# Four edge tiles weighed by one VectorE operation in a graph layer's weighted sum

## The chip, the cores and the metric

One core of a Trainium2 chip runs the whole program. The metric is the device time of one execution in microseconds; the number quoted for a kernel is the median of its runs. The engines are named as in the profile: PE (TensorE, its weight loads as PEld), DVE (VectorE), ACT (ScalarE), POOL (GpSimd) and SP (SyncE, whose DMA queue is SPq).

## The reference

The program is a network of four layers over 3125 nodes of 256 features; each layer is a graph layer and a feed-forward layer, both added to the nodes. The graph has 53125 edges, sorted by destination. The stage in question is the end of the second graph layer, an attention over incoming edges with 8 heads of 32 features:

```python
h = (x @ W.T).reshape(n, H, D)
...
h_src = h[src]
...
attn = ex / jnp.maximum(denom[dst], 1e-10)
out = jax.ops.segment_sum(h_src * attn[..., None], dst, num_segments=n)
return out.reshape(n, H * D) + bias
```

Each edge's row of 256 features is weighed, head by head, with that edge's attention, and the weighed rows are summed by destination node.

## The kernel before, in words

The edges are laid out in 416 tiles (ET) of 128 edges, one edge to a partition. An earlier step has gathered the source rows and kept them in device memory as `kept`, 104 groups of four tiles (Q = 4). `weighted_sum` (L1373) then does, for each tile t:

- SP loads a group of four tiles into one of six buffers `rows` (L1391). From the seventh group on it waits until the group six earlier is weighed (L1390). The same queue also writes zeros into the table `counts` for a later stage (L1396), one piece behind every fourth load for the first 100 groups.
- DVE weighs one tile: 256 features times 8 weights, each weight broadcast over its head's 32 features, into one of four buffers `part` (`weigh`, L1444 to L1451). A buffer is free again once TensorE has summed the tile four before (L1446).
- ACT makes the tile's one-hot matrix from the local destination numbers by two activations: Abs of the difference (L1430) into one of two buffers, and Relu of one minus that (L1434) into one of four. The Relu waits for its own Abs (L1433) and for the tile four before to be summed (L1432).
- PE multiplies the weighed rows by the one-hot, in two halves, into one of four PSUM banks (L1414). It waits for the one-hot, for the add of the tile four before, and for the weighing (L1409 to L1412).
- DVE adds the bank into the accumulator `g.acct`, which holds all nodes turned (features on partitions), at the tile's first destination node (L1463). That column comes from registers, which DVE reloads every 32 tiles (L1456). Each add waits for the one before it.

DVE's order is written out by hand: it starts with two weighs (L1452), and then the loop gives weigh t + 2 and add t in turn (L1454 to L1464). Ahead of them it negates the destination numbers (L1439) and clears the accumulator (L1440). POOL meanwhile adds the layer's bias to the nodes, 25 operations (L1403), and then issues 236 indirect DMAs (`place_weights`, L1404, recorded at L143) that fill a table for a later stage. When all adds are done, PE turns the accumulator back (L1421) and DVE adds it to the nodes (L1468). The end of the stage is a barrier of all engines (recorded at L2856).

Of the kernel before, what the change touches and what calls it, by code (L numbers as in the profile page):

```python
# [6 lines left out]
ALU, ACT, AX = mybir.AluOpType, mybir.ActivationFunctionType, mybir.AxisListType  # L7
P = 128
NODES, D = 3125, 256
# [5 lines left out]
ET = 416  # L15
U = 16
H = U // 2
Q = 4
# [118 lines left out]
def place_weights(nc, g, pool, lo, hi):  # L137

    for t in range(lo, hi):
        half = g.weights_in[t // 32 % 2]  # L140
        if t % 32 == 0 and t >= 64:
            pool.wait_ge(half, 16 * 32 * (t // 64))
        nc.gpsimd.indirect_dma_start(g.weights, bass.IndirectOffsetOnAxis(ap=g.share_cell[:, t:t + 1].bitcast(U32), axis=0),  # L143
                                     g.shares[:, t:t + 1], None).then_inc(half, 16)
# [729 lines left out]
HEADS, HD = 8, 32  # L874
# [219 lines left out]
def edge_scores(nc, g, hs, a, attr_parts, w_rows, htable, kept, alpha, dst_chunks, ids):  # L1094

    with ExitStack() as stack:
# [81 lines left out]
        def _(dve):  # L1178
            nc.vector.memset(edge_attr[:, :, :], 1.0).then_inc(ones_set, 1)

            def build(t):
                if t % Q == 0:
                    dve.wait_ge(attrs[t // Q % PARTS], 64 * (t // U + 1))
                if t >= 4:
                    dve.wait_ge(looked, t - 3)
                nc.vector.tensor_tensor(onehot_t[:, t % 4, :, :], dst[:, t // Q % PARTS, t % Q * P:(t % Q + 1) * P].unsqueeze(1).to_broadcast([P, 2, P]),  # L1186
                                        ids[:, t, :].unsqueeze(2).to_broadcast([P, 2, P]), ALU.is_equal).then_inc(hot, 1)

            def use(t):
                dve.wait_ge(looked, t + 1)  # L1190
                dve.wait_ge(relued, t + 1)
                if t >= 4:
                    dve.wait_ge(reduced, t - 3)
                nc.vector.tensor_tensor(mix[:, t % 4, :], g.ps[4 + t % 4][:, 0:D], enc[:, t % 4, :], ALU.mult).then_inc(mixed, 1)  # L1194
                dve.wait_ge(gathered[t % U], 16 * (t // U + 1))
                nc.vector.tensor_tensor(base_score[:, t:t + 1, :], g.ps[4 + t % 4][:, D:D + HEADS].unsqueeze(1),
                                        rows[:, t % U, 0:HEADS].unsqueeze(1), ALU.add).then_inc(based, 1)

            def reduce(t):
                dve.wait_ge(mixed, t + 1)  # L1200
                nc.vector.tensor_reduce(alpha[:, t:t + 1, :], mix[:, t % 4, :].rearrange("p (o h d) -> p o h d", o=1, d=HD),
                                        AX.X, ALU.add).then_inc(reduced, 1)
            LAG = 2
            for t in range(LAG):
                build(t)
            for t in range(ET):
                if t + LAG < ET:
                    build(t + LAG)
                use(t)
# [160 lines left out]
RG = 6  # L1370


def weighted_sum(nc, g, kept, weight, bias):  # L1373

    with ExitStack() as stack:
        sem = lambda n: nc.alloc_semaphore(g.tag + "w_" + n)
        sb = lambda n, s, d=F32: stack.enter_context(nc.sbuf_tensor(g.tag + "w_" + n, s, d))
        loaded = [sem(f"loaded{k}") for k in range(RG)]
        weighed, summed, added, cleared, negated, far, hot, blank, zeroed, biased, turned, raised = (sem(n) for n in (
            "weighed", "summed", "added", "cleared", "negated", "far", "hot", "blank", "counts_zeroed", "biased", "turned", "raised"))  # L1380
        rows, part = sb("rows", [P, RG, Q, D]), sb("part", [P, 4, D])
        onehot, dist, minus_local = sb("onehot", [P, 4, P]), sb("dist", [P, 2, P]), sb("minus_local", [P, ET])
        no_edges = sb("no_edges", [P, CELLS], BF16)
        block = stack.enter_context(nc.Block(g.tag + "weighted_sum"))

        @block.sync
        def _(sp):
            for k in range(ET // Q):
                if k >= RG:
                    sp.wait_ge(weighed, Q * (k - RG + 1))  # L1390
                sp.dma_start(rows[:, k % RG, :, :], kept[k]).then_inc(loaded[k % RG], 16)  # L1391
                if k % 4 == 3 and k // 4 < ST:
                    if k == 3:
                        sp.wait_ge(blank, 1)
                    c = k // 4
                    sp.dma_start(g.counts[c * P * CELLS:(c + 1) * P * CELLS, :].rearrange("(p n) o -> p (n o)", p=P), no_edges[:, :]).then_inc(zeroed, 16)  # L1396
            sp.wait_ge(zeroed, 16 * ST)

        @block.gpsimd
        def _(pool):  # L1400
            nc.gpsimd.memset(no_edges[:, :], 0.0).then_inc(blank, 1)
            for t in range(ST):
                nc.gpsimd.tensor_tensor(g.x[:, t, :], g.x[:, t, :], bias[:, :], ALU.add).then_inc(biased, 1)  # L1403
            place_weights(nc, g, pool, PLACED[1], ET)  # L1404

        @block.tensor
        def _(pe):
            for t in range(ET):
                pe.wait_ge(hot, t + 1)  # L1409
                if t >= 4:  # L1410
                    pe.wait_ge(added, t - 3)
                pe.wait_ge(weighed, t + 1)  # L1412
                for c in range(2):
                    last = nc.tensor.matmul(g.ps[t % 4][:, c * P:(c + 1) * P], part[:, t % 4, c * P:(c + 1) * P], onehot[:, t % 4, :], start=True, stop=True)  # L1414
                last.then_inc(summed, 1)
            pe.wait_ge(added, ET)
            for t in range(ST):
                if t >= 4:
                    pe.wait_ge(raised, t - 3)
                for c in range(2):  # L1420
                    last = nc.tensor.transpose(g.ps[4 + t % 4][:, c * P:(c + 1) * P], g.acct[:, c, t * P:(t + 1) * P], g.ident[:, :])  # L1421
                last.then_inc(turned, 1)

        @block.scalar
        def _(act):
            act.wait_ge(negated, 1)
            for t in range(ET):
                if t >= 2:
                    act.wait_ge(hot, t - 1)
                nc.scalar.activation(dist[:, t % 2, :], g.iota[:, 0:P], ACT.Abs, bias=minus_local[:, t:t + 1]).then_inc(far, 1)  # L1430
                if t >= 4:
                    act.wait_ge(summed, t - 3)  # L1432
                act.wait_ge(far, t + 1)  # L1433
                nc.scalar.activation(onehot[:, t % 4, :], dist[:, t % 2, :], ACT.Relu, bias=g.ones[:, 0:1], scale=-1.0).then_inc(hot, 1)  # L1434

        @block.vector
        def _(dve):
            base = [nc.vector.alloc_register(g.tag + f"base{u}") for u in range(REGS)]
            nc.vector.tensor_scalar(minus_local[:, :], g.local[:, 0:ET], -1.0, None, ALU.mult).then_inc(negated, 1)  # L1439
            nc.vector.memset(g.acct[:, :, :], 0.0).then_inc(cleared, 1)  # L1440
            dve.wait_ge(cleared, 1)
            LAG = 2

            def weigh(t):  # L1444
                if t >= 4:
                    dve.wait_ge(summed, t - 3)  # L1446
                if t % Q == 0:
                    dve.wait_ge(loaded[t // Q % RG], 16 * (t // Q // RG + 1))
                nc.vector.tensor_tensor(part[:, t % 4, :].rearrange("p (h d) -> p h d", d=HD),  # L1449
                                        rows[:, t // Q % RG, t % Q, :].rearrange("p (h d) -> p h d", d=HD),  # L1450
                                        weight[:, t, :].unsqueeze(2).to_broadcast([P, HEADS, HD]), ALU.mult).then_inc(weighed, 1)  # L1451
            for t in range(LAG):  # L1452
                weigh(t)
            for t in range(ET):  # L1454
                if t % REGS == 0:
                    nc.vector.reg_load(base, g.dstc[0:1, t:t + REGS])  # L1456
                if t + LAG < ET:
                    weigh(t + LAG)
                b = nc.vector.snap(base[t % REGS], min_val=0, max_val=ROWS - P)
                dve.wait_ge(summed, t + 1)  # L1460
                if t:
                    dve.wait_ge(added, t)
                nc.vector.tensor_tensor(g.acct[:, :, ds(b, P)], g.acct[:, :, ds(b, P)],  # L1463
                                        g.ps[t % 4][:, 0:D].rearrange("p (c n) -> p c n", c=2), ALU.add).then_inc(added, 1)  # L1464
            dve.wait_ge(biased, ST)
            for t in range(ST):
                dve.wait_ge(turned, t + 1)
                nc.vector.tensor_tensor(g.x[:, t, :], g.x[:, t, :], g.ps[4 + t % 4][:, 0:D], ALU.add).then_inc(raised, 1)  # L1468
            dve.wait_ge(raised, ST)
# [1440 lines left out]
```

## Time and profile before

| | |
|---|---|
| median of 3 runs | 4032.21 us (4030.41 to 4032.54) |
| the profiled execution | 4030.48 us |
| its span in the profile | 4028.8 us |
| busy share of the span: PE, DVE, ACT, POOL | 79%, 49%, 30%, 51% |
| the weighing, L1449 | 416 operations, 180.0 us, 433 ns mean |
| the one-hots, L1430 and L1434 | 416 each, 160.8 and 167.0 us |
| the add, L1463 | 416 operations, 175.3 us, 421 ns mean |

The span is counted from the first to the last recorded instruction; the execution's own time is 1.68 us longer. The busy shares are averages over all eight stages; what the change is worth is read from its own stage, which lies at 1633 to 1987 us of the span. In a timeline row the first number is the start and the second the length, and the bracket says how long the engine was idle before it and what released it; rows of the same kind that follow each other are merged, with their count behind the x.

### The profile page before, as it was taken

How to read it: one execution, taken by the hardware profiler on the slowest of the kernel's cores; microseconds unless marked ns; L12 is line 12 of the kernel's file. 1: busy time of each engine (PE TensorE's matmuls, PEld its weight loads, DVE VectorE, ACT ScalarE, POOL GpSimd, SP SyncE). 2: the span in 40 equal slices, each digit the busy share in tenths (PEclk: the TensorE clock that was granted, in tenths of full speed). 3: DMA queues.
4: the chain of work that ended last, by engine and by line, in shares of the span. 5: the costliest groups of instructions: out<-in, count | busy, mean ns of one | idle time of the engine just before them, and what ended most of it. 6: DMA issues, size and time to landing. Idle time of an engine off the chain costs nothing. (4 is left out here: it accounts for less than half of the span.)

```text
span 4028.8 us, 50884 instructions
## 1 busy us (share of the span) xinstructions
PE 3198.5 (79%) x14825; PEld 2223.8 (55%) x14825; DVE 1957.4 (49%) x5016; ACT 1217.9 (30%) x3052; POOL 2038.0 (51%) x2054
## 2 busy tenths in 40 slices
PE   3778775988999991688859939995598397989796
PEld 2666664865555550566536615563375243478685
DVE  6655557726888889999722230005343602120201
ACT  3555542222222220688611100002121201032231
POOL 4777764754777767677456537755443300000221
PEclk9887777989999995799979969997799698988898
DMA  5555551006999870677443255524121353330212
GB/s 174 184 185 184 176 188 40 1 14 184 265 263 263 262 231 0 196 240 242 132 123 95 63 175 150 153 66 156 32 65 53 126 173 123 105 107 1 66 37 82
DMA packets 276990, 541.38 MB, mean 134 GB/s; under 512 B 60941, under 2 KB 185690, under 8 KB 276088
## 3 DMA queue, kind: packets, MB, share of 16 engines
q1 hardware_dynamic: 198456, 394.99, 29.8%
q0 software_dynamic: 78272, 143.18, 13.3%
q8 instruction: 130, 2.13, 0.2%
q14 instruction: 132, 1.08, 0.1%
HBM read 369.53 MB, written 168.47 MB: 134 GB/s over the span
## 5 line engine op out<-in xcount | busy, mean ns | idle before, releaser
L143 POOL DMA_INDIRECT edge_weights<-shares,share_cell x416 | 467.1, 1123 | 126.7 <-issue 126.7
L1117 POOL DMA_INDIRECT layer_gnn_s_rows<-gat_rows,src_cols x416 | 401.1, 964 | 193.1 <-issue 117.5
L1165 PE MATMUL bank<-layer_gnn_h_nodes,layer_gnn_s_onehot_t 128*128 x1664 | 483.4, 413 | 0.9 <-DVE layer_gnn_s_onehot_t L1186 0.2
L495 POOL DMA_INDIRECT layer_gnn_sum_rows<-xn_rows,src_cols x416 | 419.2, 1008 | 126.7 <-issue 75.2
L133 POOL DMA_INDIRECT edge_counts<-repeats,count_cell x416 | 418.8, 1007 | 126.4 <-issue 126.4
L554 PE MATMUL bank<-layer_gnn_sum_onehot,layer_gnn_sum_rows 128*128 128x128 f32 x1664 | 319.0, 342 | 104.5 <-DMA layer_gnn_sum_rows<-xn_rows,src_cols 91.2
L554 PEld LDWEIGHTS bank<-layer_gnn_sum_onehot,layer_gnn_sum_rows 128*128 128x128 f32 x1664 | 271.8, 241 | 155.5 <-issue 95.0
L1414 PE MATMUL bank<-layer_gnn_w_onehot,layer_gnn_w_part 128*128 128x128 f32 x1664 | 291.9, 305 | 48.4 <-DVE layer_gnn_w_part L1449 28.5
L1165 PEld LDWEIGHTS bank<-layer_gnn_h_nodes,layer_gnn_s_onehot_t 128*128 128x128 f32 x1664 | 282.8, 189 | 79.4 <-issue 3.8
L2514 PE MATMUL bank<-layer_gnn_b_weights,xn_nodes 128*128 128x400 f32 x768 | 261.3, 503 | 66.7 <-DMA layer_gnn_b_weights<-edge_weights 66.7
L1414 PEld LDWEIGHTS bank<-layer_gnn_w_onehot,layer_gnn_w_part 128*128 128x128 f32 x1664 | 224.9, 198 | 115.6 <-ACT layer_gnn_w_onehot L1434 80.4
L1175 ACT ACTIVATE layer_gnn_s_enc<-bank 128x256 f32<-128x256 f32 x416 | 159.9, 384 | 399.5 <-PE bank L1158 394.7
L670 DVE TENSOR_TENSOR edge_sums_turned<-edge_sums_turned,bank 128x256 f32 x416 | 174.6, 420 | 212.8 <-PE bank L554 191.2
L2660 PE MATMUL bank<-layer_gnn_gcn_sum_counts,layer_gnn_parts 128*128 128x512 bf16 x1050 | 233.0, 386 | 39.7 <-DMA layer_gnn_gcn_sum_counts<-edge_counts 39.7
L2514 PEld LDWEIGHTS bank<-layer_gnn_b_weights,xn_nodes 128*128 128x128 f32 x768 | 147.2, 192 | 180.4 <-DMA layer_gnn_b_weights<-edge_weights 67.1
L568 ACT ACTIVATE layer_gnn_sum_onehot<-layer_gnn_sum_dist,ones 128x128 f32<-128x128 f32 x416 | 167.0, 401 | 253.4 <-PE bank L554 234.6
L1194 DVE TENSOR_TENSOR layer_gnn_s_mix<-bank,layer_gnn_s_enc 128x256 f32<-128x256 f32 x416 | 176.8, 425 | 69.2 <-PE bank L1165 10.8
L2660 PEld LDWEIGHTS bank<-layer_gnn_gcn_sum_counts,layer_gnn_parts 128*128 128x128 bf16 x1050 | 103.9, 99 | 167.7 <-DMA layer_gnn_gcn_sum_counts<-edge_counts 40.1
L1449 DVE TENSOR_TENSOR layer_gnn_w_part<-layer_gnn_w_rows,layer_gnn_alpha 128x256 f32<-128x256 f32 x416 | 180.0, 433 | 22.0 <-PE bank L1414 17.5
L2581 DVE TENSOR_TENSOR x_nodes<-x_nodes,bank 128x256 f32<-128x256 f32 x25 | 10.5, 421 | 357.4 <-PE bank L2566 357.4
L1434 ACT ACTIVATE layer_gnn_w_onehot<-layer_gnn_w_dist,ones 128x128 f32<-128x128 f32 x416 | 167.0, 402 | 46.0 <-PE bank L1414 8.5
L1430 ACT ACTIVATE layer_gnn_w_dist<-iota_row,layer_gnn_w_minus_local 128x128 f32<-128x128 f32 x416 | 160.8, 387 | 63.2 <-DVE layer_gnn_w_minus_local L1439 63.2
(603 smaller groups left out, 5678.8 us busy)
## 6 DMA issues: line engine op xcount, KB each, us to landing
kept_rows<-layer_gnn_s_rows SPq DMA_DIRECT2D x104, 512.0 KB, 4.3
layer_gnn_w_rows<-kept_rows SPq DMA_DIRECT2D x104, 512.0 KB, 4.4
edge_weights<-layer_gnn_sum_zeros SPq DMA_DIRECT2D x56, 800.0 KB
layer_gnn_b_weights<-edge_weights SPq DMA_DIRECT2D x56, 800.0 KB, 4.6
layer_gnn_gcn_sum_counts<-edge_counts SPq DMA_DIRECT2D x50, 896.0 KB, 4.6
layer_gnn_s_dst_across<-in_dst_row SPq DMA_DIRECT2D x104, 256.0 KB
edge_counts<-layer_gnn_w_no_edges SPq DMA_DIRECT2D x25, 896.0 KB
layer_ffn_e_w<-in_l1f_w SPq DMA_DIRECT2D x16, 1024.0 KB
```

The lines of the kernel that those rows point to most:

```text
L133: nc.gpsimd.indirect_dma_start(g.counts, bass.IndirectOffsetOnAxis(ap=g.cell[:, t:t + 1].bitcast(U32), axis=0), g.repeats[:, t:t + 1], Non ...
L143: nc.gpsimd.indirect_dma_start(g.weights, bass.IndirectOffsetOnAxis(ap=g.share_cell[:, t:t + 1].bitcast(U32), axis=0), g.shares[:, t:t + 1 ...
L495: nc.gpsimd.indirect_dma_start(rows[:, t % U, :], None, table, bass.IndirectOffsetOnAxis(ap=g.srcc[:, t:t + 1].bitcast(U32), axis=0)).then ...
L554: last = nc.tensor.matmul(sums(t)[:, c * P:(c + 1) * P], rows[:, t % U, c * P:(c + 1) * P], onehot[:, t % 4, :], start=True, stop=True)
L670: nc.vector.tensor_tensor(g.acct[:, :, ds(b, P)], g.acct[:, :, ds(b, P)], sums(t).rearrange("p (c n) -> p c n", c=2), ALU.add).then_inc(ad ...
L1117: nc.gpsimd.indirect_dma_start(rows[:, t % U, :], None, htable, bass.IndirectOffsetOnAxis(ap=g.srcc[:, t:t + 1].bitcast(U32), axis=0)).the ...
L1165: last = nc.tensor.matmul(g.ps[4 + t % 4][:, 0:D + HEADS], onehot_t[:, t % 4, k, :], hflat[:, ds(w * AW + (k * AW + HEADS), D + HEADS)], s ...
L1194: nc.vector.tensor_tensor(mix[:, t % 4, :], g.ps[4 + t % 4][:, 0:D], enc[:, t % 4, :], ALU.mult).then_inc(mixed, 1)
L1414: last = nc.tensor.matmul(g.ps[t % 4][:, c * P:(c + 1) * P], part[:, t % 4, c * P:(c + 1) * P], onehot[:, t % 4, :], start=True, stop=True)
L1449: nc.vector.tensor_tensor(part[:, t % 4, :].rearrange("p (h d) -> p h d", d=HD), rows[:, t // Q % RG, t % Q, :].rearrange("p (h d) -> p h ...
L2514: last = nc.tensor.matmul(g.ps[4 * c + j][:, 0:w], rows, weights[:, i % S, j * w:(j + 1) * w], start=(s == 0), stop=(s == WT - 1))
L2660: last = nc.tensor.matmul(g.ps[b][:, :], parts[:, k, s * P:(s + 1) * P], counts[:, s % S, b * 512:(b + 1) * 512], start=(s == 0 and k == 0 ...
```

## The change

One DVE operation now weighs the four tiles of a group, 1024 elements per partition with 32 weights, each broadcast over 32 features. `part` holds two groups of four tiles in place of four tiles. The semaphore `weighed` counts groups, so SP's and PE's waits are written for groups. A weigh waits until all tiles of the group two before are summed. DVE starts with one weigh, and then gives weigh k + 1 ahead of the add of tile 4k + 1.

```diff
-        rows, part = sb("rows", [P, RG, Q, D]), sb("part", [P, 4, D])
+        rows, part = sb("rows", [P, RG, Q, D]), sb("part", [P, 2, Q, D])
...
-                    sp.wait_ge(weighed, Q * (k - RG + 1))
+                    sp.wait_ge(weighed, k - RG + 1)
...
-                pe.wait_ge(weighed, t + 1)
+                pe.wait_ge(weighed, t // Q + 1)
                 for c in range(2):
-                    last = nc.tensor.matmul(g.ps[t % 4][:, c * P:(c + 1) * P], part[:, t % 4, c * P:(c + 1) * P], onehot[:, t % 4, :], start=True, stop=True)
+                    last = nc.tensor.matmul(g.ps[t % 4][:, c * P:(c + 1) * P], part[:, t // Q % 2, t % Q, c * P:(c + 1) * P], onehot[:, t % 4, :], start=True, stop=True)
...
-            LAG = 2
-
-            def weigh(t):
-                if t >= 4:
-                    dve.wait_ge(summed, t - 3)
-                if t % Q == 0:
-                    dve.wait_ge(loaded[t // Q % RG], 16 * (t // Q // RG + 1))
-                nc.vector.tensor_tensor(part[:, t % 4, :].rearrange("p (h d) -> p h d", d=HD),
-                                        rows[:, t // Q % RG, t % Q, :].rearrange("p (h d) -> p h d", d=HD),
-                                        weight[:, t, :].unsqueeze(2).to_broadcast([P, HEADS, HD]), ALU.mult).then_inc(weighed, 1)
-            for t in range(LAG):
-                weigh(t)
+
+            def weigh(k):
+                if k >= 2:
+                    dve.wait_ge(summed, Q * (k - 1))
+                dve.wait_ge(loaded[k % RG], 16 * (k // RG + 1))
+                nc.vector.tensor_tensor(part[:, k % 2, :, :].rearrange("p t (h d) -> p (t h) d", d=HD),
+                                        rows[:, k % RG, :, :].rearrange("p t (h d) -> p (t h) d", d=HD),
+                                        weight[:, Q * k:Q * (k + 1), :].rearrange("p t h -> p (t h)").unsqueeze(2).to_broadcast([P, Q * HEADS, HD]),
+                                        ALU.mult).then_inc(weighed, 1)
+            weigh(0)
             for t in range(ET):
                 if t % REGS == 0:
                     nc.vector.reg_load(base, g.dstc[0:1, t:t + REGS])
-                if t + LAG < ET:
-                    weigh(t + LAG)
+                if t % Q == 1 and t // Q + 1 < ET // Q:
+                    weigh(t // Q + 1)
```

## Rows read from the trace of the kernel before

**Rows 1.** By stretch: busy us (count) of PE, PEld, DVE, ACT, POOL; clock; DMA.

```profile
1645.62:1657.87 12.25, 10.40 (x57) 8.48 (x57) 12.16 (x29) 9.71 (x28) 11.79 (x15) 0.86 0.62 208
1657.87:1972.82 314.95, 280.29 (x1604) 215.14 (x1603) 285.95 (x803) 276.05 (x795) 236.15 (x235) 0.97 0.73 227
...
1981.80:1986.67 4.87, 0.00 (x0) 0.00 (x0) 0.00 (x0) 0.00 (x0) 0.00 (x1) 0.69 0.00 0
```

**Rows 2.** Timeline of ScalarE, 1700 to 1712 us.

```profile
1703.10 0.40 ACT L1434 ACTIVATE layer_gnn_w_onehot<-layer_gnn_w_dist,ones 128x128 f32<-128x128 f32 x1
1703.41 0.39 ACT L1430 ACTIVATE layer_gnn_w_dist<-iota_row,layer_gnn_w_minus_local 128x128 f32<-128x128 f32 x1
1703.89 0.40 ACT L1434 ACTIVATE layer_gnn_w_onehot<-layer_gnn_w_dist,ones 128x128 f32<-128x128 f32 x1
...
1711.75 0.40 ACT L1434 ACTIVATE layer_gnn_w_onehot<-layer_gnn_w_dist,ones 128x128 f32<-128x128 f32 x1
```

**Rows 3.** Waits of ScalarE, 1640 to 1980 us: total, times, longest.

```profile
ACT layer_gnn_w_onehot L1434 <- PE bank L1414: 8.5, 11, 5.7
```

**Rows 4.** Timeline of VectorE in mid-stage, and one register load.

```profile
1671.92 0.42 DVE L1449 TENSOR_TENSOR layer_gnn_w_part<-layer_gnn_w_rows,layer_gnn_alpha 128x256 f32<-128x256 f32 x1 [1.72 <-issue]
...
1703.20 0.43 DVE L1449 TENSOR_TENSOR layer_gnn_w_part<-layer_gnn_w_rows,layer_gnn_alpha 128x256 f32<-128x256 f32 x1
1703.54 0.43 DVE L1463 TENSOR_TENSOR edge_sums_turned<-edge_sums_turned,bank 128x256 f32 x1
1703.87 0.43 DVE L1449 TENSOR_TENSOR layer_gnn_w_part<-layer_gnn_w_rows,layer_gnn_alpha 128x256 f32<-128x256 f32 x1
```

**Rows 5.** Groups of VectorE by shape: count, busy us, mean ns, idle before.

```profile
L1449 DVE TENSOR_TENSOR layer_gnn_w_part<-layer_gnn_w_rows,layer_gnn_alpha 128x256 f32<-128x256 f32 x416 | 180.0, 433 | 22.0 <-PE bank L1414 17.5 <-issue 4.4
...
L1721 DVE TENSOR_TENSOR x_nodes<-x_nodes,edge_sums 128x1024 f32<-128x1024 f32 x6 | 7.3, 1225 | 19.2 <-DMA edge_sums<-layer_ffn_sw_back 19.2
...
L1363 DVE TENSOR_TENSOR layer_gnn_score_t<-layer_gnn_score_t,layer_gnn_bwd 128x512 f32<-128x512 f32 x6 | 4.2, 692 | 0.2
```

**Rows 6.** Timeline of all engines at the stage's opening.

```profile
1643.54 1.56 DVE L1449 TENSOR_TENSOR layer_gnn_w_part<-layer_gnn_w_rows,layer_gnn_alpha 128x256 f32<-128x256 f32 x2
...
1644.39 2.06 PE L1414 MATMUL bank<-layer_gnn_w_onehot,layer_gnn_w_part 128*128 128x128 f32 x8 [12.43 <-DVE layer_gnn_w_part L1449]
1645.62 0.40 ACT L1434 ACTIVATE layer_gnn_w_onehot<-layer_gnn_w_dist,ones 128x128 f32<-128x128 f32 x1 [5.71 <-PE bank L1414]
...
1646.91 0.62 DVE L1449 TENSOR_TENSOR layer_gnn_w_part<-layer_gnn_w_rows,layer_gnn_alpha 128x256 f32<-128x256 f32 x1
...
1647.78 0.61 DVE L1449 TENSOR_TENSOR layer_gnn_w_part<-layer_gnn_w_rows,layer_gnn_alpha 128x256 f32<-128x256 f32 x1
```

**Rows 7.** Timeline of POOL, and its indirect DMAs of this stage as a group.

```profile
1643.24 0.72 POOL L1403 TENSOR_TENSOR x_nodes<-x_nodes,layer_gnn_bias 128x256 f32<-128x256 f32 x1
...
1644.79 0.90 POOL L1403 TENSOR_TENSOR x_nodes<-x_nodes,layer_gnn_bias 128x256 f32<-128x256 f32 x1
...
1655.03 0.91 POOL L1403 TENSOR_TENSOR x_nodes<-x_nodes,layer_gnn_bias 128x256 f32<-128x256 f32 x1
...
1964.27 1.08 POOL L143 DMA_INDIRECT edge_weights<-shares,share_cell  x1 [0.30 <-issue]
...
L143 POOL DMA_INDIRECT edge_weights<-shares,share_cell x236 | 237.6, 1007 | 71.8 <-issue 71.8
...
L143 POOL DMA_INDIRECT edge_weights<-shares,share_cell x236: 965/972/1227, 1656.1 to 1964.3; - x118
```

**Rows 8.** Timeline of all engines at the stage's end.

```profile
1970.77 0.52 PEld L1414 LDWEIGHTS bank<-layer_gnn_w_onehot,layer_gnn_w_part 128*128 128x128 f32 x4 [0.27 <-ACT layer_gnn_w_onehot L1434]
...
1971.10 0.40 ACT L1434 ACTIVATE layer_gnn_w_onehot<-layer_gnn_w_dist,ones 128x128 f32<-128x128 f32 x1
...
1971.62 0.42 DVE L1463 TENSOR_TENSOR edge_sums_turned<-edge_sums_turned,bank 128x256 f32 x1 [0.36 <-PE bank L1414]
```

**Rows 9.** SP's row loads (L1391), time from issue to landing.

```profile
DMA to landing us min/median/max: 3.5/4.4/9.3
```

## The prediction

> **What bounds the kernel now.** The change touches one stage of eight, the weighted sum of the second graph layer, so I read that stage alone. First the table by stretch: between the first full tile and the last add it takes 12.25 + 314.95 us, some 8% of the span, and VectorE and TensorE both look nearly full there, VectorE 285.95 of 314.95 us [rows 1]. Busy time doesn't say who sets the pace, so next the timeline of ScalarE. Per tile it runs one Abs (L1430) and one Relu (L1434) that needs that Abs. From the Relu at 1703.10 to the one at 1711.75 are 11 tiles, 0.786 us each, with no gap marked: Abs to Relu takes 0.48 us, Relu to the next Abs 0.31 [rows 2]. The waits of ScalarE confirm it: TensorE held it up for 8.5 us in the whole stage, 5.7 of them once, at the start [rows 3]. Then VectorE's own pace: where it is behind and catching up, a weigh follows an add after 0.33 us and an add a weigh after 0.34, so a tile costs it 0.67 us, less than ScalarE's 0.786 [rows 4]. **ScalarE's two activations per tile set the time of this stage; VectorE has 0.12 us a tile to spare**, in which it also works off its pauses for register loads (t % 32 == 0, 1.72 us idle beside the load in the one shown; there are 13 loads) [rows 4].
>
> How much could ScalarE still gain? From the fifth Relu (1645.62) [rows 6] to the last (1971.10) [rows 8] are 411 steps; at 0.786 us they are 323.2 us, and they took 325.5. So 2.3 us are lost to all waits on TensorE and VectorE after the opening, and no change of VectorE's work in this stage can give back more than that unless ScalarE's pace changes, which this change leaves alone.
>
> **The change part by part.**
> *The weighing.* 416 operations of 256 elements go, 104 of 1024 elements come. Groups of this trace give the price: 256 elements 0.433 us mean (0.42 undisturbed), 512 elements 0.692, 1024 elements 1.225 [rows 5]. The last is an f32 operation with two SBUF operands like the new one; I take 1.22 us. In issue time four old weighs are 4 x 0.33 = 1.33 us, and the new one about 1.22 - 0.09 = 1.13 (the next operation starts 0.09 before the recorded end of one, 0.42 against 0.33). VectorE saves 0.2 us a group, 104 x 0.2 = 21 us, off the path: it only waits longer for TensorE. Worth at the end: nothing, the cover being ScalarE's 3.15 us per group against VectorE's 1.13 + 4 x 0.33 = 2.45.
>
> *The coarser waits.* Weigh k+1 stands behind the add of tile 4k, and its new wait (all tiles of group k-1 summed) has been passed by then. Behind it queue the adds of tiles 4k+1 to 4k+4, and TensorE waits for it at tile 4k+4. At the stage's end TensorE starts a tile at 1970.77 and VectorE's add starts at 1971.62, 0.85 later [rows 8]. So the wide weigh starts 0.85 + 0.33 = 1.18 after TensorE began tile 4k and ends at 2.40; TensorE wants it at 4 x 0.786 = 3.15. It is in time by some 0.7 us. The adds of tiles 4k+1 to 4k+3 wait behind the weigh and are all issued by 2.31 + 3 x 0.33 = 3.3, before the add of tile 4k+4 can start (3.15 + 0.85 = 4.0), so TensorE's four banks come free in time. A register load of some 2 us now stands ahead of the add of tile 32m, three tiles before a weigh is wanted; before, a weigh stood right behind it. Cost zero, on ScalarE's four one-hot buffers as cover.
>
> *The row loads on SP's queue.* They are released by one wide weigh in place of the fourth small one, six groups ahead as before, some 19 us; a load lands in 4.4 us, 9.3 at most [rows 9]. Zero.
>
> *The opening.* This is the one place where the path sees the change: ScalarE has four one-hots ready and waits until tile 0 is summed, and tile 0 now waits for a weigh of four tiles. Before, two weighs took 1.56 us from 1643.54, TensorE started at 1644.39, ScalarE went on at 1645.62 [rows 6]. The weighs are slow here because POOL adds the bias meanwhile (its own operations last 0.90 us beside them, 0.72 alone) [rows 7]. The wide weigh is bounded by 1.22 us (undisturbed) and 4 x 0.78 = 3.12; the nearest row is a weigh beside POOL in steady state, 0.62 against 0.42 [rows 6], so 1.22 + 4 x 0.2 = 2.0 us. The first weigh took 0.78, so ScalarE goes on 1.2 us later (0.4 to 2.3).
> Then, until POOL's adds end at 1655.94 [rows 7], the old kernel ran at 0.87 us a tile, weigh to weigh [rows 6]. The new one takes per group 2.0 - 0.09 for the weigh and 4 x 0.33 for the adds, 3.23 us against ScalarE's 3.15: it loses 0.1 in each of three groups, where the old one lost 1.2 us up to 1657.87 (28 activations, 14 steps, would take 11.0 of the 12.25 from 1645.62 [rows 1]). Sum up to there: +1.2 + 0.3 - 1.2 = +0.3. Later the old kernel lost 2.3 - 1.2 = 1.1 us; I take half of it, 0.6, as gained, since the register loads still hold up the adds. **Net: -0.3 us.** Bounds: with the weigh at 1.22 and nothing lost, 0.4 - 2.3 = -1.9; with 3.12 through POOL's adds a group takes 3.03 + 1.32 = 4.35 us, 1.2 more than ScalarE's, twice before POOL's adds end, and with no later gain that is 2.3 + 2 x 1.2 - 1.2 = +3.5.
>
> The sum stands against the profiled execution, 4030.48 us: 4030.2. The median of the runs is 1.73 above that execution, so **4031.9 us** is the prediction.
>
> **The rivals.**
> 1. *VectorE was the bound, and the fixed cost saved is time saved.* Then the 21 us come off: 4032.2 - 21 = 4011. For it: VectorE's 91% busy [rows 1]. Against it: ScalarE's unbroken 0.786 us. 3 in 100.
> The Trainium skill ("VectorE: DVE Perf Modes", the errata section) says that SBUF operations pay a fixed latency per instruction, so that few large tiles beat many small ones; by that rule alone the stage would shrink with VectorE's work. The rows agree on the operations: 312 fewer at about 0.066 us each is the 21 us.
> 2. *The wide weigh comes too late for each group (slower).* Place: TensorE's wait at tile 4k+4. It decides when the weigh lasts over some 1.9 us throughout, since then VectorE's group (weigh and four adds) exceeds 3.15. With the price beside POOL's adds for the worse case, 4 x 0.61 = 2.44, a group is 2.35 + 1.32 = 3.67, and 104 x 0.52 = 54 us go: 4086. For it: four tiles now hang on one operation. Against it: beside POOL's indirect DMAs a weigh took 0.42 to 0.43, no more than alone [rows 4]. 3 in 100.
> 3. *POOL's queue becomes the end.* Its last indirect DMA starts at 1964.27, ends about 1965.4, and the stage's computing ends at 1981.80 [rows 1, 7]: 16 us of cover. If each wide weigh held back a descriptor for its full length, POOL would gain 104 x 1.22 = 127 us, and 127 - 16 = 111 would show: 4143. The DMAs average 1.007 us here, 0.965 at least: 10 us over 236 in all, with more VectorE time beside them than the new kernel has [rows 7]. 2 in 100.
> The Trainium skill ("SBUF — State Buffer", the section on two separate sides) warns of VectorE operations that lock POOL out of its descriptor writing; that rule speaks against longer operations. In these rows the DMAs hardly feel the weighs, and the page ties the trap to two-port modes.
> 4. *The wide form costs as much per tile as before.* 4 x 0.33 = 1.33 still hides: 4032. 1 in 100.
>
> **How the numbers follow.** The forecast has 91 in 100. About 0.2% (8 us) is what a measurement of this kernel can tell from no change, and the forecast with its bounds lies inside, as does rival 4: same 0.92; faster 0.03 (rival 1); slower 0.05 (rivals 2, 3). The range takes the bounds -1.9 and +3.5 about 4032.2, and 2.1 us to either side, the spread of the three runs: 4028 to 4038. The rivals stay outside it.
>
> **What the changed profile would show.** ScalarE's step still 0.786 us; VectorE busy some 50 us less in the stage, the weigh 104 times at 1.22 us, waiting for TensorE at the adds; ScalarE's first Relu after the opening 1.2 us later; the stage's last add within 2 us of where it was. Wrong would be: weighs over 1.9 us in mid-stage, TensorE waiting for the weigh every fourth tile, a ScalarE step other than 0.786, or POOL's last DMA later than VectorE's last operation.

## The result and the profile after

The changed kernel takes **4083.4 us** in the median of 6 runs (4082.0 to 4086.7) against 4033.6 for the kernel before (6 runs, 4030.4 to 4036.6): 1.0124 times as long, 95% interval 1.0111 to 1.0137. It was forecast at 4031.9, within 4028 to 4038. The profiled execution took 4082.0 us, its span is 4080.1.

The groups of the stage, in the window from 1630 to 2050 us (count, busy us, mean ns, then the idle time ahead of them and what ended it):

```profile
L143 POOL DMA_INDIRECT edge_weights<-shares,share_cell x236 | 293.2, 1242 | 71.8 <-issue 71.8
L1414 PE MATMUL bank<-layer_gnn_w_onehot,layer_gnn_w_part 128*128 128x128 f32 x1664 | 247.2, 302 | 135.9 <-DVE layer_gnn_w_part L1447 132.2 <-ACT layer_gnn_w_onehot L1434 3.4
...
L1461 DVE TENSOR_TENSOR edge_sums_turned<-edge_sums_turned,bank 128x256 f32 x416 | 174.8, 420 | 87.9 <-DVE edge_sums_turned L1461 43.5 <-issue 24.4 <-PE bank L1414 20.0
L1434 ACT ACTIVATE layer_gnn_w_onehot<-layer_gnn_w_dist,ones 128x128 f32<-128x128 f32 x416 | 167.1, 402 | 87.7 <-PE bank L1414 58.6 <-ACT layer_gnn_w_dist L1430 0.4
...
L1447 DVE TENSOR_TENSOR layer_gnn_w_part<-layer_gnn_w_rows,layer_gnn_alpha 128x1024 f32<-128x1024 f32 x104 | 127.9, 1230 | 0.1
```

The weigh does what it was costed at: 104 operations, 1.23 us, 127.9 us in place of 180.0 [rows 5]. Three other lines have changed. The adds (L1461) last 420 ns as before, but VectorE now stands idle ahead of them, 43.5 us of it for the add just before. And POOL's indirect DMAs last 1.242 us in the mean in place of 1.007 [rows 7], 55.6 us more in all. TensorE (L1414) waits 132.2 us for the weigh; its line before had 28.5:

```profile
L1414 PE MATMUL bank<-layer_gnn_w_onehot,layer_gnn_w_part 128*128 128x128 f32 x1664 | 291.9, 305 | 48.4 <-DVE layer_gnn_w_part L1449 28.5 <-ACT layer_gnn_w_onehot L1434 3.3
```

**The adds.** The timeline of VectorE in mid-stage:

```profile
1750.87 1.22 DVE L1447 TENSOR_TENSOR layer_gnn_w_part<-layer_gnn_w_rows,layer_gnn_alpha 128x1024 f32<-128x1024 f32 x1
1752.01 0.41 DVE L1461 TENSOR_TENSOR edge_sums_turned<-edge_sums_turned,bank 128x256 f32 x1
1752.62 0.42 DVE L1461 TENSOR_TENSOR edge_sums_turned<-edge_sums_turned,bank 128x256 f32 x1 [0.20 <-DVE edge_sums_turned L1461]
1753.24 0.42 DVE L1461 TENSOR_TENSOR edge_sums_turned<-edge_sums_turned,bank 128x256 f32 x1 [0.20 <-DVE edge_sums_turned L1461]
1753.86 0.42 DVE L1461 TENSOR_TENSOR edge_sums_turned<-edge_sums_turned,bank 128x256 f32 x1 [0.20 <-PE bank L1414]
1754.20 1.22 DVE L1447 TENSOR_TENSOR layer_gnn_w_part<-layer_gnn_w_rows,layer_gnn_alpha 128x1024 f32<-128x1024 f32 x1
...
1759.00 0.42 DVE L1461 TENSOR_TENSOR edge_sums_turned<-edge_sums_turned,bank 128x256 f32 x1 [2.01 <-issue]
```

From add to add it is 0.62 us, not the 0.33 that stood between an add and a weigh [rows 4]. Each add waits until the one before it is done (the kernel's wait on `added`), and that takes 0.20 us beyond the recorded end. Before, a weigh filled the gap. A group now costs VectorE 1754.20 - 1750.87 = 3.33 us, more than ScalarE's 3.15. With that, nothing makes up for the register loads any more (2.01 us idle in the last row; 24.4 us over 12 of them). That makes about 104 x 0.18 + 24 = 43 us, and VectorE ends its part of the stage 45.1 us later, counted from the stage's first POOL operation: 393.9 us in place of 348.8.

**POOL.** Its timeline in the same stretch, to be laid beside the weighs at 1750.87 and 1754.20:

```profile
1751.18 1.75 POOL L143 DMA_INDIRECT edge_weights<-shares,share_cell  x1 [0.30 <-issue]
1753.23 0.97 POOL L143 DMA_INDIRECT edge_weights<-shares,share_cell  x1 [0.30 <-issue]
1754.51 1.75 POOL L143 DMA_INDIRECT edge_weights<-shares,share_cell  x1 [0.31 <-issue]
```

A DMA that starts while a weigh runs lasts until 0.84 us after the weigh's recorded end (1752.09 to 1752.93); one that starts beside the adds, which have one input in PSUM, takes 0.97. A held DMA, a free one and their gaps make 3.33 us, just one group. So POOL falls into step with VectorE, and every second DMA is held up by 0.78 us until a register load breaks the step: 83 of the 236 last over 1.1 us.

The Trainium skill ("SBUF — State Buffer", the section on who interferes with whom) says that where VectorE and GpSimd contend, whichever issues first gets the ports that they share for its whole instruction, and the other is blocked. The rows agree where the weigh starts first, and not where the DMA does: with two accumulators (below) a weigh that started 0.13 us into a DMA ran its 1.22 us, and the DMA its 0.97. The section has an operation with two inputs in SBUF contend with a GpSimd instruction that reads SBUF, but infers that it does not stop descriptor writing. Here such an operation holds the DMA, and the rows decide; which part of the DMA waits, they don't tell.

**The end of the stage.** The engines' drains at the end of the block (POOL's is recorded from when its queue gets there; its end is the start plus the length), first of the kernel before:

```profile
L1375 POOLq DRAIN  x1: 36070/36070/36070, 1949.3 to 1949.3; - x1
...
L1375 DVEq DRAIN  x1: 17/17/17, 1982.0 to 1982.0; - x1
```

and of the changed one:

```profile
L1375 POOLq DRAIN  x1: 38288/38288/38288, 2002.0 to 2002.0; - x1
...
L1375 DVEq DRAIN  x1: 17/17/17, 2024.3 to 2024.3; - x1
```

POOL's drain ended at 1985.4 before, 20 us behind its last DMA and **3.4 us behind VectorE: POOL already ended this stage**. Now it ends at 2040.3, 16 us behind VectorE. The waits of VectorE in the stage show both: the adds' gaps, and 17.6 us until the next stage. Before, that last wait was 4.9 us (second fence).

```profile
DVE edge_sums_turned L1461 <- DVE edge_sums_turned L1461: 43.5, 216, 0.6
DVE edge_sums_turned L1461 <- issue: 24.4, 12, 2.3
DVE edge_sums_turned L1461 <- PE bank L1414: 20.0, 85, 1.5
DVE ln_stats L1861 <- PEq L2854: 17.6, 1, 17.6
```

```profile
DVE ln_stats L1863 <- PEq L2856: 4.9, 1, 4.9
```

POOL's chain adds up: 55.6 us for the DMAs, 1.6 for the bias operations (21.2 us against 19.6), 0.6 for the drain, 57.8 in all; the stage is 57.7 us longer (411.1 against 353.4). The span grew by 51.3: the stage began 2.9 us earlier in this execution, and what follows it took 3.6 us less, 3.5 of them in the last graph layer. That the last graph layer is some 3 us shorter is so in every kernel here that is built from the changed one; why was not looked into.

### The profile page after: what moved, and what is told of

Read it like the earlier page. It is cut to its first block and busy times, and to the rows that moved or that the text cites. A ratio compares the mean times of both kernels' runs of the same rounds, so it can differ in the third digit from the quotient of the medians.

```text
span 4080.1 us, 50571 instructions
## 1 busy us (share of the span) xinstructions
PE 3153.4 (77%) x14825; PEld 2222.3 (54%) x14825; DVE 1943.8 (48%) x4704; ACT 1217.6 (30%) x3052; POOL 2099.3 (51%) x2054
## 5 line engine op out<-in xcount | busy, mean ns | idle before, releaser
L143 POOL DMA_INDIRECT edge_weights<-shares,share_cell x416 | 522.7, 1256 | 126.6 <-issue 126.6
L495 POOL DMA_INDIRECT layer_gnn_sum_rows<-xn_rows,src_cols x416 | 422.2, 1015 | 126.7 <-issue 76.7
L1414 PE MATMUL bank<-layer_gnn_w_onehot,layer_gnn_w_part 128*128 128x128 f32 x1664 | 247.2, 302 | 135.9 <-DVE layer_gnn_w_part L1447 132.2
L1414 PEld LDWEIGHTS bank<-layer_gnn_w_onehot,layer_gnn_w_part 128*128 128x128 f32 x1664 | 222.3, 208 | 161.0 <-ACT layer_gnn_w_onehot L1434 100.3
L670 DVE TENSOR_TENSOR edge_sums_turned<-edge_sums_turned,bank 128x256 f32 x416 | 174.6, 420 | 212.5 <-PE bank L554 194.7
L1461 DVE TENSOR_TENSOR edge_sums_turned<-edge_sums_turned,bank 128x256 f32 x416 | 174.8, 420 | 87.9 <-DVE edge_sums_turned L1461 43.5
```

The lines of the kernel that those rows point to most:

```text
L495: nc.gpsimd.indirect_dma_start(rows[:, t % U, :], None, table, bass.IndirectOffsetOnAxis(ap=g.srcc[:, t:t + 1].bitcast(U32), axis=0)).then ...
```

## The experiments

Theory A: the adds in a row make VectorE the bound. Theory B: the wide weighs hold POOL's DMAs back, and POOL's drain ends the stage. Each kernel takes one away. All spans of the stage, from its first POOL operation in us, out of the drains and of the next stage's first POOL operation:

| kernel | VectorE done | POOL drained | next stage | mean DMA |
|---|---|---|---|---|
| before | 348.8 | 352.1 | 353.4 | 1.007 |
| changed | 393.9 | 409.9 | 411.1 | 1.242 |
| wide, 140 DMAs | 393.8 | 242.3 | 395.0 | 1.230 |
| small, 140 DMAs | 348.9 | 210.7 | 350.1 | 1.003 |
| four small in a row | 422.2 | 348.9 | 423.4 | 0.989 |
| wide, two accumulators | 357.1 | 391.4 | 392.7 | 1.164 |
| the same, 140 DMAs | 356.6 | 235.8 | 357.9 | 1.158 |
| pairs | 365.9 | 400.1 | 401.4 | 1.207 |
| small, four DMAs moved | 353.9 | 346.5 | 355.1 | 1.004 |

**The wide weigh with fewer DMAs.**

```diff
-            place_weights(nc, g, pool, PLACED[1], ET)
+            place_weights(nc, g, pool, PLACED[1], 320)
```

(and the two waits of the stage that uses the weights, for 320 tiles). The kernel leaves out the placing of the weights of the last 96 edge tiles.

> The changed kernel, but POOL issues 140 indirect DMAs in this stage, not 236 (the placing of the weights of the last 96 edge tiles is left out). Theory A (the adds, now three in a row behind each other, cost VectorE 0.62 us each in place of 0.33, so VectorE became slower than ScalarE): VectorE ends the stage's work as late as in the changed kernel, and only what POOL's drain came later than VectorE goes: 16 us, so about 4067 us. Theory B alone (the wide weighs only hold back POOL, whose drain ends the stage): the whole loss goes, about 4030 us.

Measured 4068.0 us, 1.0079 times the kernel before (1.0064 to 1.0095). VectorE's end hasn't moved (393.8), and the stage now ends 1.2 us behind it. So theory A stands without POOL, for 41.6 us of the stage, and POOL adds 16 on top.

**The small weighs with fewer DMAs.** The same edit to the kernel before.

> The kernel before with 140 indirect DMAs in place of 236 (the same part left out). If POOL's drain already ended this stage before the change, as its record ends 3.4 us behind VectorE's, 3.4 us go: about 4030 us against 4033.6. If VectorE ended it, as the prediction had it (16 us of cover for POOL), nothing changes: 4033.6 us.

Measured 4024.9 us, 0.9981 times (0.9971 to 0.9990). In the trace the stage is 3.3 us shorter and VectorE ends it, the wait for the next stage 1.5 us in place of 4.9:

```profile
DVE ln_stats L1863 <- PEq L2856: 1.5, 1, 1.5
```

That settles what ended the stage before: POOL. The median fell by more than that, 8.5 us. In the profiled execution this stage also begins 5.6 us earlier (kernels that are the same up to there begin it at 1627.6 to 1634.7 us), and what follows takes 2.2 us less; why the median fell by 8.5 us was not traced further.

**Four small weighs in a row**, in the order and with the waits of the changed kernel.

```diff
-                nc.vector.tensor_tensor(part[:, k % 2, :, :]...
+                for u in range(Q):
+                    nc.vector.tensor_tensor(part[:, k % 2, u, :]...
```

> The changed kernel's order and waits, but the four tiles of a group are weighed by four operations of 256 elements, one behind the other. Theory A: a group is 4 x 0.33 + 3 x 0.62 + 0.34 = 3.52 us of VectorE against 3.15 of ScalarE; 104 x 0.37 = 39 us and 13 register loads of 2 us that nothing makes up: VectorE ends 60 to 65 us later than before, about 4095 us. Theory B (the width of one operation is what holds POOL back): the DMAs last 1.0 us in the mean as before, and with no loss but POOL's the time is 4034 to 4040 us. Mean DMA near 1.24 us here would say that it is the stretch of weighs, not the width, that holds POOL back.

Measured 4092.3 us, 1.0146 times (1.0130 to 1.0162). VectorE's timeline has the same chain of adds, with no wide operation in it:

```profile
1750.36 0.41 DVE L1461 TENSOR_TENSOR edge_sums_turned<-edge_sums_turned,bank 128x256 f32 x1
1750.97 0.42 DVE L1461 TENSOR_TENSOR edge_sums_turned<-edge_sums_turned,bank 128x256 f32 x1 [0.20 <-DVE edge_sums_turned L1461]
1751.59 0.42 DVE L1461 TENSOR_TENSOR edge_sums_turned<-edge_sums_turned,bank 128x256 f32 x1 [0.20 <-DVE edge_sums_turned L1461]
1752.21 0.42 DVE L1461 TENSOR_TENSOR edge_sums_turned<-edge_sums_turned,bank 128x256 f32 x1 [0.20 <-PE bank L1414]
1752.55 1.43 DVE L1448 TENSOR_TENSOR layer_gnn_w_part<-layer_gnn_w_rows,layer_gnn_alpha 128x256 f32<-128x256 f32 x4
```

VectorE ends 73 us later than before (60 to 65 were expected; in mid-stage a group takes 3.54 us, near the 3.52 of the sum, but the first three, beside POOL's bias operations, take 5.10, 5.12 and 4.46). POOL is hardly held back:

```profile
L143 POOL DMA_INDIRECT edge_weights<-shares,share_cell x236 | 233.5, 989 | 71.8 <-issue 71.8
```

So the loss on VectorE comes from the order, not from the width; what holds POOL is one operation's length, not a stretch of weighs.

**The wide weigh with two accumulators**, so that the adds don't wait for each other.

```diff
-                if t:
-                    dve.wait_ge(added, t)
-                nc.vector.tensor_tensor(g.acct[:, :, ds(b, P)], g.acct[:, :, ds(b, P)],
...
+                if t > 1:
+                    dve.wait_ge(added, t - 1)
+                nc.vector.tensor_tensor(sums[t % 2][:, :, ds(b, P)], sums[t % 2][:, :, ds(b, P)],
...
+            dve.wait_ge(added, ET)
+            nc.vector.tensor_tensor(sums[0], sums[0], sums[1], ALU.add).then_inc(added, 1)
```

> The changed kernel with its wide weigh, but even and odd tiles are added into two accumulators, so that an add waits for the add two before it and not for the last; the second accumulator is cleared by ScalarE ahead of its one-hots, and one VectorE operation of some 7 us adds the two at the end. Theory A alone: ScalarE's pace of 0.786 us returns, and the time is 4033.6 + 7 = 4041 us. Theory B: POOL's DMAs still last about 1.24 us in the mean and its drain ends the stage some 50 us late, 4080 to 4088 us. Both: VectorE ends within 10 us of before, POOL's drain as late as in the changed kernel.

Measured 4064.6 us, 1.0077 times (1.0061 to 1.0092). The adds are back at 0.33 us and wait only for TensorE (`xn_nodes` is the second accumulator). The edit takes away both the wait for the add just before and the accumulator shared with it; the run doesn't part the two.

```profile
1752.49 1.22 DVE L1450 TENSOR_TENSOR layer_gnn_w_part<-layer_gnn_w_rows,layer_gnn_alpha 128x1024 f32<-128x1024 f32 x1
1753.62 0.42 DVE L1466 TENSOR_TENSOR xn_nodes<-xn_nodes,bank 128x256 f32 x1
1753.95 0.42 DVE L1466 TENSOR_TENSOR edge_sums_turned<-edge_sums_turned,bank 128x256 f32 x1
...
1755.29 0.42 DVE L1466 TENSOR_TENSOR edge_sums_turned<-edge_sums_turned,bank 128x256 f32 x1 [0.36 <-PE bank L1416]
1755.63 1.22 DVE L1450 TENSOR_TENSOR layer_gnn_w_part<-layer_gnn_w_rows,layer_gnn_alpha 128x1024 f32<-128x1024 f32 x1
```

A group is 3.14 us again, ScalarE's pace, and VectorE ends 8.3 us behind the kernel before, 7.1 of it for adding the accumulators. POOL alone costs the stage 39 us: theory B stands without A. The time came out under the 4080 to 4088 that theory B was given. POOL's timeline shows why:

```profile
1752.36 0.97 POOL L143 DMA_INDIRECT edge_weights<-shares,share_cell  x1 [0.30 <-issue]
...
1759.28 1.56 POOL L143 DMA_INDIRECT edge_weights<-shares,share_cell  x1 [0.30 <-issue]
1761.15 0.96 POOL L143 DMA_INDIRECT edge_weights<-shares,share_cell  x1 [0.30 <-issue]
1762.41 1.57 POOL L143 DMA_INDIRECT edge_weights<-shares,share_cell  x1 [0.30 <-issue]
```

Where groups follow each other at 3.14 us, the DMAs fall into step with them too, but a held one then lasts 1.56 us in place of 1.75, and fewer are held: 71 of the 236 last over 1.1 us. The mean is 1.164 us, though one DMA, caught by the 7.1 us operation, took 7.65.

**Both costs away**: the two accumulators and 140 DMAs, with the same placing left out.

> The wide weigh with the two accumulators of the run before and 140 indirect DMAs in place of 236 (the placing of the weights of the last 96 edge tiles is left out), so that both suspected costs are gone. If the two are all: VectorE's last add comes as early as in the kernel before, 340 us after the stage's start, the stage's end 8 us later for the adding of the two accumulators, and the time is that of the small weighs with 140 DMAs plus 8: 4024.9 + 8.4 = 4033 us. A third cost of the wide weigh would show as more than that. If narrower VectorE work were worth something by itself, it would be under 4030.

Measured 4030.7 us, 0.9994 times (0.9984 to 1.0004). Against the small weighs with 140 DMAs the stage is 7.8 us longer, VectorE's end 7.7, as the adding of the accumulators has it. No third cost is left, and the 52 us less of VectorE's busy time are worth nothing.

**Weighs of two tiles**, each with two adds behind it.

```diff
...
-                if t % Q == 1 and t // Q + 1 < ET // Q:
-                    weigh(t // Q + 1)
+                if t % 2 == 1 and t // 2 + 2 < ET // 2:
+                    weigh(t // 2 + 2)
```

The weigh itself and the waits for it are written for pairs.

> Weighs of two tiles (512 elements, 0.69 us), and after each two adds. Theory A: two tiles cost VectorE 0.60 + 0.62 + 0.34 = 1.56 us against ScalarE's 1.57, so nothing is lost per tile, but 13 register loads of 2 us are not made up: VectorE ends about 20 to 26 us later than before. Theory B: an operation of 0.69 us holds a DMA back by at most 0.4 us, so the mean DMA lies between 1.01 and 1.15 us, and POOL's drain ends 0 to 30 us later. Together 4050 to 4063 us; near 4033 would say that neither the chain of the adds nor the width matters at this size.

Measured 4071.7 us, 1.0098 times (1.0083 to 1.0113), above the 4050 to 4063 expected. VectorE ends 17 us later, a little under what was expected. The DMAs are the miss: 1.207 us in the mean, nearly as bad as beside the wide weigh, and POOL's drain ends 48 us later.

```profile
L143 POOL DMA_INDIRECT edge_weights<-shares,share_cell x236: 965/1249/1480, 1658.8 to 2014.4; - x118
```

The median is 1.249 us; with 0.30 of issue that is 1.55, the length of VectorE's step of two tiles (1.56). The DMAs fall into step again, now most of them behind a weigh (191 of the 236 last over 1.1 us); the expectation had a mean of 1.15 at most.

**Four DMAs moved ahead**, out of this stage into the end of the one before, in the kernel before.

```diff
-PLACED = (160, 180)
+PLACED = (160, 184)
```

> The kernel before with four of POOL's indirect DMAs issued at the end of the softmax stage ahead of this one, where POOL is idle for 43 us. If POOL's drain ended the stage by 3.4 us before, POOL now ends 4 x 1.31 = 5.2 us earlier, VectorE ends the stage, and 3.4 us go: about 4030 us against 4033.4. If the softmax stage then waits for POOL's drain, it grows by as much as the drain comes later than its last VectorE operation, and nothing is gained.

Measured 4027.8 us, 0.9995 times (0.9986 to 1.0004): not told apart from no change. POOL drains 5.6 us earlier, near the 5.2 expected, and VectorE ends the stage; but in the profiled execution VectorE's adding to the nodes stood still once, and the profile names no engine of the core as the cause:

```profile
1983.24 8.40 DVE L1468 TENSOR_TENSOR x_nodes<-x_nodes,bank 128x256 f32<-128x256 f32 x24 [4.55 <-remote]
```

Without these 4.6 us the stage would be 350.5 us, the 3 us of gain that the small weighs with 140 DMAs show. It stays open whether the pause belongs to this kernel. The stage also began later here than in any other kernel (1638.1 us), but not because of POOL, which had then been idle for 33.4 us.

## Why the prediction was wrong

*The bound.* ScalarE's 0.786 us a tile was read rightly, and so was VectorE's slack of 0.12 us in the old order. Wrong was that ScalarE's pace also set the end of the stage. The 4.87 us in which no engine worked [rows 1] were in view and were not asked about; POOL's drain filled them up to 1985.4.

*The weighing* was sized rightly: 1.23 us each in the mean, 104 of them.

*The price of the adds, the first step that failed.* "1.13 + 4 x 0.33 = 2.45", on which the account of the coarser waits rests too, took the issue time of an add from rows where a weigh stands between the adds [rows 4]. The wait on `added` was in the code, and no row of the kernel before has one add straight behind another at full pace, so 0.33 had no row. The runs put 0.62 there for three of the four: 3.33 us a group. That turned "in time by some 0.7 us" into TensorE's wait for the weigh, 132.2 us in place of 28.5, and took from VectorE the slack for its register loads, which the prediction had set at zero with ScalarE's buffers as cover.

*Rival 2* named the outcome, VectorE's group over 3.15 us and 4086 us, but for a longer weigh; the weigh kept its 1.22, and the adds grew. That its number came near the measured one is luck.

*Rival 3, the second step that failed,* named the other cause and was dismissed by a cover of 16 us that did not exist. It was reckoned from POOL's last DMA to VectorE's last operation; the drain takes 20 us more, so the cover was 3.4 us less than nothing, and every DMA held up was time. The sign that the prediction set for it, POOL's last DMA later than VectorE's last operation, never showed: that DMA ended at 2019.6 us and VectorE at 2024.0, and still POOL ended the stage. Its price, 127 us for 104 full lengths, was too high: a DMA waits only for what is left of the weigh, and 55.6 us came of it. "The DMAs hardly feel the weighs" was true of operations of 0.42 us only; the warning of the Trainium skill that stood beside it ("SBUF — State Buffer", the section on two separate sides) pointed the right way.

*The opening* (1.51 us for the first wide weigh, in place of 2.0) and the row loads on SP's queue didn't matter.

*The range* held only the cases in which ScalarE set the pace (rival 4, at 4032, among them, though the prediction puts all rivals outside). The two failed steps overlap: A alone makes the stage 41.6 us longer, B alone 39.3 (with the adding of the accumulators), both 57.7.

## What to carry to other kernels

Before merging small operations, look at what they stood between: an operation that alternates with a chain of dependent ones hides the chain's waits, and the price of the dependent one must come from two in a row. For an engine that "has long finished", look for its drain and for the idle stretch at the stage's end before calling the difference cover. And a longer VectorE operation like the weigh, with both inputs in SBUF, holds an indirect DMA of POOL that starts beside it until it is done, so its width is a cost on POOL's queue even where VectorE has time to spare.

## What the runs showed of the hardware that was not expected

- A VectorE add that waits for the one before it starts 0.62 us after it, 0.29 more than one with another operation in between (0.33).
- An f32 VectorE operation with both inputs in SBUF holds back POOL's indirect DMAs that start while it runs: they last 0.97 us alone, and in step with the groups 1.75 beside a weigh of 1024 elements (1.56 with two accumulators) and 1.25 beside one of 512; beside 256 the mean is 0.99 to 1.01. A held DMA ends 0.84 us behind the weigh (1752.09 to 1752.93), so its cost depends on when it starts, and that on the two periods. The adds, with one input in PSUM, do not hold it (0.97).
- POOL's drain at the end of the stage ended 20 to 22 us behind the last recorded indirect DMA in the kernels with 232 or 236 of them (1965.4 to 1985.4 before, 2019.6 to 2040.3 changed), but only 3 to 6 us behind in those with 140 (1872.3 to 1875.5 with the wide weigh). What it waits for in that time, no run here shows.
